# A two-layer quantized feed-forward beside a gated scan: the second norm's reciprocal root by a power on GpSimd, and scale products and the first rounding moved to ScalarE

## The edit

GpSimd raises variance plus 1e-5 to the power -0.5 for each tile, one column, and VectorE refines that with one Newton step in place of the bit trick and three. ScalarE now makes the two dequantization scales (ST_D1, ST_D2) and the four scale columns beside the first quantized tile. ScalarE's first rounding writes fp16 with an offset of 1536 into the tile that is transposed, VectorE takes the offset off in place, and the first product reads its stationary operand as fp16. New semaphores order the new writers and readers; their declarations, and those of the small tiles VAR, RSD, EXPO, ST_M1 and ST_M2, are left out below.

```diff
+        Q1H = QX1[:, :, 0:1024].bitcast(FP16)
+        XF1H = XF1[:, :, :, :].bitcast(FP16)
...
             r = n % 2
             x_ready(v, n)
             if n >= 2:
-                v.wait_ge(s_q1, n - 1)
+                v.wait_ge(s_r1, 2 * (n - 1))
             else:
                 v.wait_ge(s_wsgn, 46)
...
             v.drain()
             v.reduce_max(TL[:, 0:1], U1[:, r, :], axis=AX, apply_absolute_value=True)
             v.drain()
-            v.tensor_scalar(TL[:, 1:2], TL[:, 0:1], 1e-5, 1.0 / 127.0, A.max, A.mult)
+            v.tensor_scalar(ST_M1[:, n:n + 1], TL[:, 0:1], 1e-5, 1.0 / 127.0, A.max, A.mult)
             v.drain()
-            v.reciprocal(ST_S1[:, n:n + 1], TL[:, 1:2])
-            v.tensor_scalar(ST_D1[:, n:n + 1], TL[:, 1:2], SW[:, 1:2], None, A.mult)
+            v.reciprocal(ST_S1[:, n:n + 1], ST_M1[:, n:n + 1])
             v.drain().then_inc(s_vd, 1)
 
         def ln1_quant(v, n):
 
             r = n % 2
-            if n >= 2:
-                v.wait_ge(s_xf[r], 16 * (n // 2))
-            else:
-                v.wait_ge(s_tr, 31 + n)
-            v.tensor_scalar(QX1[:, r, 1024:1152:32], ST_S1[:, n:n + 1].to_broadcast([128, 4]), SW[:, 0:1], None,
-                            A.mult)
-            v.wait_ge(s_r1, n + 1)
-            v.tensor_scalar(QX1[:, r, 0:1024], U1[:, r, :], -MAGIC, None, A.add)
+            v.wait_ge(s_r1, 2 * (n + 1))
+            v.tensor_scalar(Q1H[:, r, :], Q1H[:, r, :], -HALF, None, A.add)
             v.drain().then_inc(s_q1, 1)
 
         def act_r1(sc, n):
             r = n % 2
             sc.wait_ge(s_vd, n + 1)
-            sc.activation(U1[:, r, :], U1[:, r, :], ACT.Identity, bias=CST[:, 0:1],
+            if n >= 2:
+                sc.wait_ge(s_xf[r], 16 * (n // 2))
+            else:
+                sc.wait_ge(s_tr, 31 + n)
+            sc.activation(Q1H[:, r, :], U1[:, r, :], ACT.Identity, bias=CST[:, 2:3],
                           scale=ST_S1[:, n:n + 1]).then_inc(s_r1, 1)
+            sc.activation(QX1[:, r, 1024:1152:32], ST_S1[:, n:n + 1].to_broadcast([128, 4]), ACT.Copy,
+                          scale=SW[:, 0:1]).then_inc(s_r1, 1)
+            sc.activation(ST_D1[:, n:n + 1], ST_M1[:, n:n + 1], ACT.Copy, scale=SW[:, 1:2]).then_inc(s_d1, 1)
 
         def sp_xf(sync, n):
             r = n % 2
...
+                v.memset(EXPO[:, :], -0.5)
...
                     g.wait_ge(s_xo[n % 4], 16 * (n // 4 + 1))
                     g.dma_start(rows(out_h, n), OUTF[:, n % 2, :], accum_op=A.add).then_inc(s_acc[n % 2], 16)
 
+                def rsd(n):
+                    r = n % 2
+                    g.wait_ge(s_var, n + 1)
+                    g.tensor_tensor(RSD[:, r:r + 1], VAR[:, r:r + 1], EXPO[:, :], A.pow).then_inc(s_pow, 1)
+
                 g.wait_ge(s_mmq, NSLOT)
                 g.dma_start(BL2[:, :], bl2_h[:, :]).then_inc(s_bl2, 16)
                 g.wait_ge(s_gel, 4)
                 for n in range(4):
                     store_x(n)
+                rsd(0)
                 for n in (4, 5):
                     next_x(n)
                 for n in (4, 5):
                     store_x(n)
                 for n in range(NTL + 1):
+                    if 1 <= n < NTL:
+                        rsd(n)
                     if n + 6 < NTL:
                         next_x(n + 6)
                     if n >= 2:
...
                     v.drain()
                     v.tensor_scalar(TA[:, 2:4], TA[:, 0:2], 1.0 / 4096.0, None, A.mult)
                     v.drain()
-                    v.scalar_tensor_tensor(TA[:, 4:5], TA[:, 2:3], TA[:, 2:3], TA[:, 3:4], A.mult, A.subtract)
+                    v.scalar_tensor_tensor(TA[:, 4:5], TA[:, 2:3], TA[:, 2:3], TA[:, 3:4], A.mult, A.subtract,
+                                           reverse1=True)
+                    v.drain()
+                    v.tensor_scalar(VAR[:, r:r + 1], TA[:, 4:5], 0.0, 1e-5, A.max, A.add).then_inc(s_var, 1)
                     if n == 0:
                         v.wait_ge(s_g2l, 16)
                         v.wait_ge(s_mmq, NSLOT)
...
                     v.drain()
                     if n >= 1 and n + 2 < NTL:
                         ln1_quant(v, n + 2)
-                    v.tensor_scalar(TA[:, 5:6], TA[:, 4:5], -1.0, 0.0, A.mult, A.max)
-                    v.drain()
-                    v.tensor_scalar(TA[:, 6:7], TA[:, 5:6], 1e-5, None, A.add)
-                    v.tensor_scalar(TA[:, 7:8], TA[:, 5:6], 0.5, 0.5e-5, A.mult, A.add)
-                    v.drain()
-                    v.tensor_scalar(TA[:, 8:9].bitcast(I32), TA[:, 6:7].bitcast(I32), 1, None, A.logical_shift_right)
-                    v.drain()
-                    v.tensor_scalar(TA[:, 9:10].bitcast(I32), TA[:, 8:9].bitcast(I32), -1.0, SEED, A.mult, A.add)
-                    for _ in range(3):
-                        v.drain()
-                        v.scalar_tensor_tensor(TA[:, 10:11], TA[:, 9:10], TA[:, 7:8], TA[:, 9:10], A.mult, A.mult)
-                        v.drain()
-                        v.scalar_tensor_tensor(TA[:, 9:10], TA[:, 10:11], 1.5, TA[:, 9:10], A.subtract, A.mult)
+                    v.tensor_scalar(TA[:, 5:6], VAR[:, r:r + 1], 0.5, None, A.mult)
+                    v.drain()
+                    v.wait_ge(s_pow, n + 1)
+                    v.scalar_tensor_tensor(TA[:, 6:7], RSD[:, r:r + 1], TA[:, 5:6], RSD[:, r:r + 1], A.mult, A.mult)
+                    v.drain()
+                    v.scalar_tensor_tensor(TA[:, 9:10], TA[:, 6:7], 1.5, RSD[:, r:r + 1], A.subtract, A.mult,
+                                           reverse0=True)
                     v.drain()
                     if n == 0:
                         v.wait_ge(s_bl2, 16)
...
                         finish(n - 2)
                     v.reduce_max(TA[:, 11:12], U2[:, :], axis=AX, apply_absolute_value=True)
                     v.drain()
-                    v.tensor_scalar(TA[:, 12:13], TA[:, 11:12], 1e-5, 1.0 / 127.0, A.max, A.mult)
-                    v.drain()
-                    v.reciprocal(ST_S2[:, r:r + 1], TA[:, 12:13])
-                    v.tensor_scalar(ST_D2[:, n % 4:n % 4 + 1], TA[:, 12:13], SW[:, 3:4], None, A.mult)
+                    if n >= 2:
+                        v.wait_ge(s_d2, n - 1)
+                    v.tensor_scalar(ST_M2[:, r:r + 1], TA[:, 11:12], 1e-5, 1.0 / 127.0, A.max, A.mult)
+                    v.drain()
+                    v.reciprocal(ST_S2[:, r:r + 1], ST_M2[:, r:r + 1])
                     v.drain().then_inc(s_vsc, 1)
 
                 def quant2(n, c):
...
+                    v.wait_ge(s_d2, n + 1)
...
+                    if c == 0:
+                        sc.wait_ge(s_d1, n + 1)
...
                     sc.wait_ge(s_vsc, n + 1)
                     if n >= 1:
                         sc.wait_ge(s_q2, 4 * n)
+                    if c == 1:
+                        if n >= 4:
+                            sc.wait_ge(s_of, n - 3)
+                        sc.activation(ST_D2[:, n % 4:n % 4 + 1], ST_M2[:, r:r + 1], ACT.Copy,
+                                      scale=SW[:, 3:4]).then_inc(s_d2, 1)
                     sc.activation(QX2O[:, 1024 * c:1024 * (c + 1)], U2[:, 1024 * c:1024 * (c + 1)], ACT.Identity,
                                   bias=CST[:, 2:3], scale=ST_S2[:, r:r + 1]).then_inc(s_r2, 1)
 
...
                                          start=True, stop=False)
                         for h in range(2):
                             for k in range(8):
-                                mm = t.matmul(o[h], XF1[:, r, k, :],
+                                mm = t.matmul(o[h], XF1H[:, r, k, :],
                                               W1T[:, k, 1024 * c + 512 * h:1024 * c + 512 * (h + 1)],
                                               start=False, stop=(k == 7))
                         mm.then_inc(s_m1, 1)
```

More of the change, by code:

```diff
@@ L133, in build_program @@
         s_vd = SEM("s_vd")
+        s_d1 = SEM("s_d1")
         s_r1 = SEM("s_r1")
@@ L140, in build_program @@
         s_h1f = SEM("s_h1f")
+        s_var = SEM("s_var")
+        s_pow = SEM("s_pow")
         s_vsc = SEM("s_vsc")
+        s_d2 = SEM("s_d2")
         s_r2 = SEM("s_r2")
@@ L170, in build_program @@
         ST_S1 = SB("st_s1", [128, 32], F32)
+        ST_M1 = SB("st_m1", [128, 32], F32)
         ST_D1 = SB("st_d1", [128, 32], F32)
@@ L175, in build_program @@
         ST_S2 = SB("st_s2", [128, 2], F32)
+        ST_M2 = SB("st_m2", [128, 2], F32)
+        VAR = SB("var", [128, 2], F32)
+        RSD = SB("rsd", [128, 2], F32)
+        EXPO = SB("expo", [128, 1], F32)
         ST_D2 = SB("st_d2", [128, 4], F32)
@@ L809, in finish_last @@
                     v.drain()
+                    v.wait_ge(s_d2, NTL)
                     for h in range(2):
```

## The computation

```python
xn = layernorm(x)                                  # all of it for each sequence
x = x + attn(xn) + ffn(xn)

def attn(x):   # rmsnorm, then one product with w_qkva (3072 x 1024)
    q, kv, a = split(rmsnorm(x) @ w_qkva.T)
    return q * scan(kv, sigmoid(a))                # s_t = a_t * s_(t-1) + kv_t

def act_quant(x):                                  # one scale for a row
    scale = 127.0 / clip(max(abs(x)), 1e-05)
    return clip(round(x * scale), -128, 127) / scale

def ffn(x):    # T = 4096, D = 1024, H = 4096; weights quantized to -1, 0, 1 times a scale
    h = layernorm(x, ln1_g, ln1_b)
    h = gelu(act_quant(h) @ quant(w1).T + b1)
    h = layernorm(h, ln2_g, ln2_b)                 # (h - mu) * rsqrt(var + 1e-5) * g + b
    return act_quant(h) @ quant(w2).T + b2
```

## Baseline

| what | before |
|---|---|
| median of 3 runs (lowest to highest) | 1327.03 us (1326.71 to 1327.75) |
| span of the profiled execution, slowest core | 1326.5 us |
| spans of the 8 cores | 1320.2 to 1326.5 us |
| TensorE busy (PE) | 1272.3 us, 96% |
| VectorE busy (DVE) | 1053.1 us, 79% |
| ScalarE busy (ACT) | 750.5 us, 57% |
| GpSimd busy (POOL) | 135.1 us, 10% |
| the chain that ended last | PE 77%, DVE 11%, DVEq 4%, issue 3%, DMA 3%, ACT 2% |

### One profiled run, no edit

One profiled execution on the slowest core, in us unless ns is written; L12 is line 12 of the kernel. 1 busy time (PEld: TensorE's weight loads), 2 busy tenths in 40 slices (PEclk: granted clock), 3 DMA queues, 4 the chain that ended last, 5 costly groups with the idle time before them and its releaser, 6 DMA issues.

```text
span 1326.5 us, 20024 instructions; the slowest of 8 cores (1320.2 to 1326.5 us)
## 1 busy us (share of the span) xinstructions
PE 1272.3 (96%) x6113; PEld 570.2 (43%) x6148; DVE 1053.1 (79%) x1699; ACT 750.5 (57%) x1108; POOL 135.1 (10%) x230
## 2 busy tenths in 40 slices
PE   3999999998999999999999899999999999999997
PEld 2444444444434344444444344444444444444443
DVE  6876787768686887887888988888888888888773
ACT  3778677865766555545555455445555445555441
POOL 3030122101211000000100100000000000000000
PEclk9999999999999999999999999999999999999999
DMA  9999499936797567655566565564655575633445
GB/s 270 331 303 303 120 287 320 290 112 169 220 211 200 109 118 122 132 97 97 106 116 114 112 133 111 108 124 99 122 127 97 105 122 104 85 68 66 71 81 88
DMA packets 253403, 197.99 MB, mean 149 GB/s; under 512 B 211824, under 2 KB 220016, under 8 KB 253040
## 3 DMA queue, kind: packets, MB, share of 16 engines
q0 software_dynamic: 32096, 117.46, 34.5%
q1 hardware_dynamic: 221056, 78.97, 30.6%
q10 hardware_dynamic: 144, 0.26, 0.1%
HBM read 105.96 MB, written 41.42 MB: 111 GB/s over the span
## 4 chain that ended last, share of the span: by engine, by line
PE 77%; DVE 11%; DVEq 4%; issue 3%; DMA 3%; ACT 2%; SPq 1%; POOL 0%; ACTq 0%; POOLq 0%
PE pp L915 29%; PE p L945 29%; PE pa L638 15%; PE pp L911 1%; DVE u L770 1%; DMA qx2f<-qx 1%; DVE ks L460 1%; DVEq L462 1%; PE pt L600 1%; DVE bns L363 1%; DVE u L746 1%; DMA wst<-w 1%; DVEq L365 1%; DMA xb<-x 1%; DVE ta L774 1%
## 5 line engine op out<-in xcount | busy, mean ns | idle before, releaser
L915 PE MATMUL pp<-w1t,xf 128*128 128x512 fp8e4 x2048 | 454.7, 380 | 0.0
L945 PE MATMUL p<-w2f,qx2f 128*128 128x512 fp8e4 x1920 | 421.1, 380 | 4.4 <-DVE outf L800 3.6
L638 PE MATMUL pa<-xrf,wqt 128*128 128x512 bf16 x1501 | 341.4, 385 | 7.6 <-DVE ks L460 3.1
L845 ACT ACTIVATE h<-pp,st_d 128x1024 bf16<-128x1024 f32 x128 | 142.5, 1113 | 286.9 <-PE pp L915 286.2
L915 PEld LDWEIGHTS pp<-w1t,xf 128*128 128x128 bf16 x2048 | 195.5, 98 | 242.3 <-issue 16.7
L945 PEld LDWEIGHTS p<-w2f,qx2f 128*128 128x128 bf16 x1920 | 188.2, 98 | 232.6 <-issue 7.6
L638 PEld LDWEIGHTS pa<-xrf,wqt 128*128 128x128 bf16 x1536 | 150.8, 99 | 186.6 <-issue 17.0
L862 ACT ACTIVATE qx2o<-u,cst,st_s 128x1024 f16<-128x1024 f32 x128 | 148.1, 1227 | 115.4 <-DVEq L780 115.4
L746 DVE SCALAR_TENSOR_TENSOR u<-h,ta,g 128x1024 f32<-128x1024 bf16 (+1 forms) x95 | 151.6, 1650 | 6.8 <-ACT qx2o L862 6.4
L854 ACT ACTIVATE sqj<-h 128x1024 bf16<-128x1024 bf16 x128 | 135.3, 1057 | 19.2 <-ACT h L845 0.9
L770 DVE SCALAR_TENSOR_TENSOR u<-u,ta,bl 128x4096 f32<-128x4096 f32 x32 | 143.5, 4484 | 2.8 <-issue 0.4
(11 more groups left out here) (122 smaller groups left out, 881.0 us busy)
## 6 DMA issues: line engine op xcount, KB each, us to landing
wst<-w POOLq DMA_DIRECT2D x44, 512.0 KB, 7.5
xb<-x SPq DMA_DIRECT2D x36, 512.0 KB, 8.8
w2f<-w POOLq DMA_DIRECT2D x32, 512.0 KB, 12.8
out<-xb POOLq DMA_DIRECT2D x31, 512.0 KB, 7.5
out<-outf POOLq DMA_DIRECT2D x31, 512.0 KB, 7.2
xb<-x POOLq DMA_DIRECT2D x28, 512.0 KB, 5.0
at_scr<-atb SPq DMA_DIRECT2D x16, 512.0 KB, 8.5
u<-w POOLq DMA_DIRECT2D x14, 512.0 KB, 7.9
```

Of the source, the lines that this page charges most:

```text
L638: mm = t.matmul(PS[3 * (s % 2) + q][:, :], WQT[:, 3 * j + q, c, :], XRF[:, i % 2, c, :], start=(c == 0), stop=(c == 7))
L845: sc.activation(H1[:, r, 1024 * c:1024 * (c + 1)], PP[g % 3][:, :], ACT.Gelu, scale=ST_D1[:, n:n + 1], accum_out=GT[:, r, 0, c:c + 1]).the ...
L915: mm = t.matmul(o[h], XF1[:, r, k, :], W1T[:, k, 1024 * c + 512 * h:1024 * c + 512 * (h + 1)], start=False, stop=(k == 7))
L945: mm = t.matmul(P[:, 512 * h:512 * (h + 1)], QX2F[:, r, k, :], W2T[:, k, 512 * h:512 * (h + 1)], start=(k == 0), stop=(k == 31))
```

## Forecast, written ahead of the run

TensorE was taken to bound the second stage, so gains come only at its waits: 1.5 us at the first tile, 3.6 at the turn, 1.5 at the end, 6.6 of 1327.0; 1320.4, stated as 1321.0 us, range 1318.5 to 1325.5.

## Measured

Change in run time: -0.82%.

| | before | after |
|---|---|---|
| median of 5 runs (lowest to highest), us | 1326.77 (1326.71 to 1327.75) | 1316.65 (1315.61 to 1319.26) |
| span of the profiled execution, slowest core, us | 1326.5 | 1314.8 |
| spans of the 8 cores, us | 1320.2 to 1326.5 | 1309.4 to 1314.8 |

The ratio is 0.9918, with a 95% interval of 0.9905 to 0.9931: the kernel is faster by 10.1 us by the medians and by 10.9 us by the ratio. Forecast were 1321.0 us, with a range of 1318.5 to 1325.5 us.

A forecast was written before the change was run, and what follows sets the result against it.

The forecast's parts named there:

- Work taken from VectorE pays only where TensorE waits: Second stage: TensorE waits in three places, 4.5 us at first tile, 3.6 at the turn, 4.0 at last transposes.
- Each tile's chain on VectorE gets some 1.8 us shorter: VectorE's reciprocal root: 2.9 us becomes about 0.8, less about 0.25 for the variance, some 1.8 us less per tile.
- Forming the variance earlier: VectorE's chain in each tile: forming the variance sooner adds about 0.25 us.
- The first tile gives 1.5 us: First tile's 4.5 us wait: chain shorter by 1.8 less some 0.3 for added small ScalarE steps, 1.5 us.
- the whole 3.6 us wait should go: Output tile where the order turns: TensorE's wait of 3.6 us disappears entirely.
- the chain holds two tiles' roots, over 4 us: At the turn: VectorE's chain contains two tiles' roots, over 4 us, so the 3.6 us wait should go.
- The end gives 1.5 us: Last tile: the chain gets 1.5 us shorter and TensorE starts its last product that much earlier.
- may be lost to ScalarE's additions: Whole kernel: ScalarE's added work may lose some of the gain, so 1321.0 us was said in place of 1320.4.
- No wait for GpSimd's power: Under the large normalizing step: the power has from 910.3 to 918.0 us to run, so no wait is expected.
- The forecast sum of 6.6 us: Whole kernel: gains at the first tile, the turn and the end together, 6.6 us of 1327.0.

The follow-up runs named there:

- shorter root alone: Kernel before with the power on GpSimd and one Newton step, scales and first rounding as before: 0.9929 of the time of before (0.9907 to 0.9951).
- ScalarE's part alone: Kernel after with the old root (bit trick and three Newton steps on VectorE) put back: 0.9984 of the time of before (0.9970 to 0.9997).

## Afterwards

### Why the prediction was wrong

The kernel took 1316.65 us, 10.1 us less than before, where 1321.0 us were forecast, 6 us less. The main cause was foreseen, its size was not. VectorE's work between two output tiles got shorter, so TensorE no longer waited for it at the turn, the place at tiles 10 and 11 where VectorE's order of finishing tiles changes. Half of the gain lies there: the turn's stretch fell from 55.08 to 49.65 us, by 5.4 of the 10.8 us that the stretches add up to (medians of the 8 cores). The forecast put it at 3.6 us.

- **Work taken from VectorE pays only where TensorE waits: right.** Over 18 tiles TensorE took 520.22 us before and after, though VectorE did 54 us less in the whole kernel.
- **Each tile's chain on VectorE gets some 1.8 us shorter: right for the root itself, too much at the turn.** From the root's first operation to the step it guards 0.83 us are left of 2.59, 1.76 less. Forming the variance earlier was taken at 0.25 us and is free where VectorE waits for ScalarE anyway; in the turn's tiles it does cost 0.25 us, which leaves 1.5 us for each of them.
- **The first tile gives 1.5 us: right,** 1.66 us measured; with the shorter root alone 1.46.
- **At the turn "the whole 3.6 us wait should go", counted as 3.6 us: the step that failed.** The wait went, but its length was taken for its price. Before, TensorE's granted clock was 0.59 over the 4 us behind the 3.6 us of idling, and the product there, 64 matmuls, took 15.66 us in place of 13.98. So the turn was worth 5.4 us: 3.6 of waiting, 1.7 of slow matmuls and 0.2 of overlap with the product ahead, which a waiting product loses. The row of 15.66 us, among others of 13.8, stood in the chain of waits before the change. Two runs show that the turn is the cause: with the short root in the two tiles of the turn alone, the kernel took 0.9950 of the time of before, and its turn was 4.7 us shorter; with dead VectorE work of some 2 us put back into each of these two tiles of the changed kernel, the turn grew by 5.2 us, and the kernel by 4.4.
- **At the turn "the chain holds two tiles' roots, over 4 us": too much, without harm to the sum.** With the shorter root alone the wait fell by 2.9 us, to 0.6. That was short enough for full speed behind it on all 8 cores; the rest of the wait went with the work moved to ScalarE.
- **The end gives 1.5 us: too low.** It gave 2.4 us, with the root alone 2.2. VectorE's and ScalarE's chain up to the last tile's first transposing DMA got 1.61 us shorter (from the start of the second product two tiles earlier: 26.05 us before, 24.44 after). The rest lies in when the transposes land, and that scatters: with the end of the code unchanged, it took 53.4 to 57.6 us on the 8 cores. How much of the 0.8 us above the chain is the change was not settled.
- **Some of it "may be lost to ScalarE's additions", 0.6 us: about right for what is lost, and blind to what they give.** The small operations delay a Gelu ahead of the turn by 0.38 us in every kernel that has them. With ScalarE's part alone, though, the kernel took 0.9984 of the time of before (0.9970 to 0.9997), as the wait at the turn fell from 3.6 to 2.3 us and its second product kept its clock on 6 of 8 cores.
- **No wait for GpSimd's power: right, by a small margin.** In tiles 1 to 10 the power took 4.9 us, held up by VectorE's large operation, and in tile 10 it ended 0.4 us before VectorE needed it. VectorE waited for it only once, 0.28 us at the first tile.

The forecast sum of 6.6 us becomes 9.3 with the turn at 5.4 and the end at 2.4. A further 0.5 us lies just behind the first tile's wait: before, the matmuls there ran slower on three cores than on the others, and two cores waited for a transpose (0.6 and 0.8 us); that this is the change is not shown. The first stage was 1.24 us shorter, and it is not shown that this is the change either: two kernels with the same first stage differed there by 1.8 us (395.7 and 393.9).

### What to carry to other kernels

Price a TensorE wait by what follows it as well: look at how long the next matmuls take against the same ones elsewhere in the trace, in the same view, and add the difference to the wait. The slow matmuls go only when the wait gets short enough: here they went with 0.6 us left, and at the first tile they stayed with 2.9 us left on 7 of 8 cores. A shorter chain on an engine that does not set the pace is worth the sum of such waits alone, so two tiles of 32 gave about half of this change. Parts that shorten the same chain do not add (4.6 and 3.0 us alone at the turn, 5.4 together): once the wait is gone, the rest is slack. It is some 0.9 us here: the output tile ended at 726.41 and the second product began at 727.54, while a product that waits for its tile began 0.25 us behind it.

### What the runs showed of the hardware

**A wait of TensorE has a price that jumps.** The second product at the turn on 8 cores of each kernel, by the wait before it (64 matmuls; with no wait by the timeline, else by the chain of waits):

| wait, us | second product behind it, us |
|---|---|
| none (after) | 13.98 on all 8 |
| 0.6 (shorter root alone, in all tiles or in tiles 10 and 11) | 13.97 on all 16 |
| 1.8 (after, with dead work in tiles 10 and 11) | 13.97 on 1 |
| 2.3 (ScalarE's part alone) | 13.97 on 6, 15.66 on 2 |
| 3.6 to 3.7 (before) | 13.97 on 2, 15.53 to 16.91 on 6 |
| 3.5 to 3.6 (after, with dead work in tiles 10 and 11) | 15.31 to 16.82 on 7 |

The 0.6 us cost no more than their length and the lost overlap. Two other places in the six kernels add to this, by the product of 32 matmuls behind the wait (7.08 us at full speed). Behind the Gelu wait ahead of the turn it was at full speed on all 24 cores with 1.2 us, and on 23 of 24 with 1.6 us. Behind the first tile's wait it was slow on 14 of 16 cores with 2.9 us, on 4 of 8 with 3.1 or 3.2 us, and on all 24 with 4.2 to 4.6 us. So waits of 0.6 and 1.2 us left the next matmuls at full speed on all 40 cores, and longer ones, from 1.6 us up, slowed them on some cores and not on others.

**GpSimd's one-column power ends only after VectorE's large operation.** In the timeline of after, tiles 10 and 11, the last with its operation in one piece and the first with it in four:

```profile
691.25 4.48 DVE L769 SCALAR_TENSOR_TENSOR u<-h,ta,g 128x4096 f32<-128x4096 bf16 x1
691.46 4.91 POOL L692 TENSOR_TENSOR rsd<-var,expo 128x1 f32<-128x1 f32 x1 [18.22 <-DVE var L760]
...
712.54 4.87 DVE L769 SCALAR_TENSOR_TENSOR u<-h,ta,g 128x1024 f32<-128x1024 bf16 x4
712.74 1.51 POOL L692 TENSOR_TENSOR rsd<-var,expo 128x1 f32<-128x1 f32 x1 [10.99 <-DVE var L760]
```

Where it starts 0.2 us into a VectorE operation of 4.48 us, it takes 4.91 us and ends 0.64 us after that operation. Where the operation is cut into four of 1.28 us or so, it takes 1.51 us, and at the last tile, where it starts before VectorE's operation does (1272.93 against 1272.97), 0.56 us. VectorE's own operation stays at 4.48 us. The Trainium skill (GPSIMD Engine Reference, Key points) states that GpSimd shares its SBUF interfaces with VectorE and contends with VectorE operations that have two SBUF inputs, which this one has (H1 and G2); the trace agrees, and shows that one column can be held up for the whole of such an operation.
